# Dividing the adjacency stream at every 1024 columns in place of every two tiles

## What was changed

The stream of tiles 0 to 59 lies in five turns of the ring, of 15000 columns each. A turn is divided into 13 loads of 1024 columns and one of 1688; a load may hold the end of one tile and the start of the next. A tile's ScalarE instruction waits for every load that holds a part of it and that no earlier tile has waited for. A load waits until the last tile it touches may be overwritten. Semaphores for loads go from 12 to 13. The pieces of tiles 60 to 77 are loaded as before. The host lays the blocks out to match.

```diff
-SINGLES = 2
-LOADS = [(t,) for t in range(SINGLES)] + [(t, t + 1) for t in range(SINGLES, WHOLE_TILES, 2)]
-LOADS += [(i,) for i in range(WHOLE_TILES, N_PIECES)]
-LOAD_OF = [load for load, pieces in enumerate(LOADS) for _ in pieces]
-CUT = 256
+CHUNK = 1024
+Load = namedtuple("Load", "lo hi pieces")
+LOADS = []
+for turn_ in range(0, WHOLE_TILES, A_UNITS):
+    in_turn_ = min(A_UNITS, WHOLE_TILES - turn_) * USERS
+    cuts_ = [*range(0, in_turn_ - CHUNK, CHUNK), in_turn_]
+    for lo_, hi_ in zip(cuts_, cuts_[1:]):
+        LOADS.append(Load(lo_, hi_, range(turn_ + lo_ // USERS, turn_ + (hi_ - 1) // USERS + 1)))
...
+FIRST_LOAD = [min(n for n in range(N_LOADS) if i_ in LOADS[n].pieces) for i_ in range(N_PIECES)]
+LAST_LOAD = [max(n for n in range(N_LOADS) if i_ in LOADS[n].pieces) for i_ in range(N_PIECES)]
+LOAD_SEMS = 13
...
 def raw_freed(load):
-    last = LOADS[load][-1]
-    freed = pieces_before(last, raw_window(last))
-    if lies_in_stream(load) and load_span(load)[1] > (last % A_UNITS + 1) * USERS:
-        freed = max(freed, pieces_before(last + 1, A_UNITS))
-    return freed
+    last = LOADS[load].pieces[-1]
+    return pieces_before(last, raw_window(last))
...
-                sp.dma_start(a_ring[:, lo:hi], source).then_inc(a_in[load % A_UNITS], 16)
+                sp.dma_start(a_ring[:, lo:hi], source).then_inc(a_in[load % LOAD_SEMS], 16)
...
-                if X_LOAD in pieces:
+                if load == FIRST_LOAD[X_LOAD]:
...
-                    if LOAD_BEFORE[items] in pieces:
+                    if load == FIRST_LOAD[LOAD_BEFORE[items]]:
...
-                if TAIL_LOAD in pieces:
+                if load == LAST_LOAD[TAIL_LOAD]:
...
             def high_piece(i):
-                act.wait_ge(a_in[LOAD_OF[i] % A_UNITS], (LOAD_OF[i] // A_UNITS + 1) * 16)
+                for load in range(LAST_LOAD[i - 1] + 1 if i else 0, LAST_LOAD[i] + 1):
+                    act.wait_ge(a_in[load % LOAD_SEMS], (load // LOAD_SEMS + 1) * 16)
```

More of the change, by code:

```diff
@@ L54 @@
 FINISH_AFTER = (LAST_PIECE[0] + 1, LAST_PIECE[2], LAST_PIECE[2])
-SINGLES = 2
-LOADS = [(t,) for t in range(SINGLES)] + [(t, t + 1) for t in range(SINGLES, WHOLE_TILES, 2)]
-LOADS += [(i,) for i in range(WHOLE_TILES, N_PIECES)]
-N_LOADS = len(LOADS)
-LOAD_OF = [load for load, pieces in enumerate(LOADS) for _ in pieces]
-assert [i for pieces in LOADS for i in pieces] == list(range(N_PIECES))
 A_UNITS, HIGH_UNITS, LOW_UNITS = 12, 8, 6
@@ L66 @@
 SHRINK_FROM = 54
-CUT = 256
+CHUNK = 1024
[6 more added lines that the diff above has]
+        LOADS.append(Load(lo_, hi_, range(turn_ + lo_ // USERS, turn_ + (hi_ - 1) // USERS + 1)))
+for i_ in range(WHOLE_TILES, N_PIECES):
+    at_ = i_ % A_UNITS * USERS
+    LOADS.append(Load(at_, at_ + len(PIECES[i_].tiles) * sum(WIDTHS[b_] for b_ in PIECES[i_].banks), range(i_, i_ + 1)))
+N_LOADS = len(LOADS)
+FIRST_LOAD = [min(n for n in range(N_LOADS) if i_ in LOADS[n].pieces) for i_ in range(N_PIECES)]
+LAST_LOAD = [max(n for n in range(N_LOADS) if i_ in LOADS[n].pieces) for i_ in range(N_PIECES)]
+LOAD_SEMS = 13
 GROUP_SIZES = (GROUP_TILES,) * (TILES // GROUP_TILES)
@@ L133, in pitch @@
     return -(-cols // 64) * 64
[L136 to L154, removed]
 def load_cols(load):
-    lo, hi = load_span(load)
-    return hi - lo
+    return LOADS[load].hi - LOADS[load].lo
 def raw_at(i):
@@ L177, in raw_freed @@
 def raw_freed(load):
-    last = LOADS[load][-1]
-    freed = pieces_before(last, raw_window(last))
-    if lies_in_stream(load) and load_span(load)[1] > (last % A_UNITS + 1) * USERS:
-        freed = max(freed, pieces_before(last + 1, A_UNITS))
-    return freed
+    last = LOADS[load].pieces[-1]
+    return pieces_before(last, raw_window(last))
 BLOCK_AT = [sum(P * pitch(load_cols(load)) for load in range(n)) for n in range(N_LOADS + 1)]
-assert all(pieces[0] % A_UNITS + len(pieces) <= A_UNITS for pieces in LOADS)
-assert all(len(pieces) == 1 and piece_cols(PIECES[pieces[0]]) <= USERS for pieces in LOADS if pieces[0] >= WHOLE_TILES)
+assert WHOLE_TILES % A_UNITS == 0
 def product_cols(piece, tile, b):
@@ L260, in build @@
         item_in = [sem(f"item_in{s}") for s in range(ITEM_SLOTS)]
-        a_in = [sem(f"a_in{s}") for s in range(A_UNITS)]
+        a_in = [sem(f"a_in{s}") for s in range(LOAD_SEMS)]
         out_stored = sem("out_stored")
@@ L341, in load_pieces @@
             def load_pieces(load):
-                lo, hi = load_span(load)
+                lo, hi = LOADS[load].lo, LOADS[load].hi
                 if raw_freed(load):
@@ L345, in load_pieces @@
                 source = adj_blocks[BLOCK_AT[load]:BLOCK_AT[load + 1]].rearrange("(p c) -> p c", p=P)[:, 0:hi - lo]
-                sp.dma_start(a_ring[:, lo:hi], source).then_inc(a_in[load % A_UNITS], 16)
+                sp.dma_start(a_ring[:, lo:hi], source).then_inc(a_in[load % LOAD_SEMS], 16)
             sp.dma_start(first[:, :], first_cols).then_inc(first_in, 16)
-            for load, pieces in enumerate(LOADS):
-                if X_LOAD in pieces:
+            for load in range(N_LOADS):
+                if load == FIRST_LOAD[X_LOAD]:
                     sp.dma_start(xr[:, :], x_rows).then_inc(x_in, 16)
@@ L653 @@
         blocks = np.zeros(BLOCK_AT[-1], f)
-        for load, pieces in enumerate(LOADS):
-            lo, hi = load_span(load)
-            if lies_in_stream(load):
+        for load, (lo, hi, pieces) in enumerate(LOADS):
+            if pieces[0] < WHOLE_TILES:
                 turn = pieces[0] // A_UNITS * A_UNITS
```

## What the kernel has to compute

```python
h_user = jnp.maximum(_layernorm(x, axis=-1), 0.0)              # x: 10000 x 128
h = item_feat @ W_item.T + b_item                              # 10000 x 128
b = h_user @ W_user.T + b_user
out = x + jax.nn.relu(adj @ h + b)                             # adj: 10000 x 10000, fp32
```

## Where the time went without the edit

| what | value |
|---|---|
| time, median of 3 runs (lowest to highest) | 181.65 us (181.56 to 181.74) |
| profiled execution: its own time | 181.58 us |
| span of its slowest core | 179.9 us |
| TensorE busy | 166.3 us, 92% |
| VectorE busy | 144.7 us, 80% |
| ScalarE busy | 111.0 us, 62% |
| DMA queue q1, share of 16 engines | 94.1%, 56.59 MB |
| mean granted TensorE clock | 0.98 |

### One profiled run, no edit

One profiled execution on the slowest core, in us unless ns is written; L12 is line 12 of the kernel. 1 busy time (PEld: TensorE's weight loads), 2 busy tenths in 40 slices (PEclk: granted clock), 3 DMA queues, 4 the chain that ended last, 5 costly groups with the idle time before them and its releaser, 6 DMA issues.

```text
span 179.9 us, 2437 instructions; the slowest of 8 cores (178.4 to 179.9 us)
## 1 busy us (share of the span) xinstructions
PE 166.3 (92%) x898; PEld 140.6 (78%) x898; DVE 144.7 (80%) x154; ACT 111.0 (62%) x109; POOL 0.7 (0%) x6
## 2 busy tenths in 40 slices
PE   6539399999999999999999998999999999999992
PEld 4428288788888888888888886878888888889872
DVE  3358499779997997797959874998979999876792
ACT  3051574989394855658358627776576968666750
POOL 1000000000000000000000000000000000000000
PEclk9987969999999999999999999999999999999999
DMA  5999999999999999999999999999999999999822
GB/s 145 259 320 332 329 345 336 334 336 361 328 341 337 348 341 338 345 333 348 335 342 323 335 337 336 351 343 333 333 353 340 333 308 307 335 314 336 307 77 84
DMA packets 9883, 56.74 MB, mean 315 GB/s; under 512 B 1120, under 2 KB 1664, under 8 KB 6160
## 3 DMA queue, kind: packets, MB, share of 16 engines
q1 hardware_dynamic: 9872, 56.59, 94.1%
HBM read 55.95 MB, written 0.64 MB: 315 GB/s over the span
## 4 chain that ended last, share of the span: by engine, by line
PE 71%; DMA 19%; DVE 2%; issue 2%; SPq 2%; ACT 1%; DVEq 0%
PE sums L538 61%; DMA a_ring<-adj_blocks 19%; PE h_ps L531 8%; ACT high_ring L379 1%; PE sums L616 1%; DVE low_ring L442 1%; SPq L346 1%; DVE h_low L434 1%; DVE h_sum L427 1%; PE h_ps L571 0%; SPq L338 0%; SPq L353 0%; PE sums L610 0%; SPq L352 0%; SPq L351 0%
## 5 line engine op out<-in xcount | busy, mean ns | idle before, releaser
L442 DVE TENSOR_TENSOR low_ring<-a_ring,high_ring 128x1250 fp32r<-128x1250 f32 (+3 forms) x85 | 111.7, 1350 | 22.6 <-ACT high_ring L379 22.4
L379 ACT ACTIVATE high_ring<-a_ring 128x1250 fp32r<-128x1250 f32 (+3 forms) x85 | 95.0, 1157 | 49.3 <-DMA a_ring<-adj_blocks 49.0
L538 PE MATMUL sums<-high_ring,h_high 128*128 128x512 f32 (+1 forms) x234 | 60.7, 363 | 8.0 <-ACT high_ring L379 8.0
L538 PE MATMUL sums<-low_ring,h_high 128*128 128x512 f32 (+1 forms) x234 | 59.9, 361 | 0.3 <-DVE low_ring L442 0.3
L538 PE MATMUL sums<-high_ring,h_low 128*128 128x512 f32 (+1 forms) x234 | 59.4, 358 | 0.0
L538 PEld LDWEIGHTS sums<-high_ring,h_high 128*128 128x128 f32 x234 | 39.1, 191 | 14.9 <-issue 8.7
L538 PEld LDWEIGHTS sums<-low_ring,h_high 128*128 128x128 f32 x234 | 39.1, 192 | 8.7 <-DVE low_ring L442 1.8
L538 PEld LDWEIGHTS sums<-high_ring,h_low 128*128 128x128 f32 x234 | 39.0, 191 | 7.1
L531 PE MATMUL h_ps<-first,item_ring 128*128 128x128 f32 x144 | 19.1, 286 | 0.0
L531 PEld LDWEIGHTS h_ps<-first,item_ring 128*128 128x128 f32 x144 | 18.1, 202 | 0.6
L372 ACT ACTIVATE h_high<-h_sum 128x768 fp32r<-128x768 f32 x13 | 10.8, 833 | 12.4 <-DVE h_sum L427 12.4
(11 more groups left out here) (36 smaller groups left out, 21.0 us busy)
## 6 DMA issues: line engine op xcount, KB each, us to landing
a_ring<-adj_blocks SPq DMA_DIRECT2D x19, 1280.0 KB, 18.2
a_ring<-adj_blocks SPq DMA_DIRECT2D x18, 512.0 KB, 8.5
a_ring<-adj_blocks SPq DMA_DIRECT2D x5, 1228.0 KB, 18.4
a_ring<-adj_blocks SPq DMA_DIRECT2D x5, 1152.0 KB, 18.4
item_ring<-item_groups SPq DMA_DIRECT2D x6, 768.0 KB, 14.0
a_ring<-adj_blocks SPq DMA_DIRECT2D x5, 339.0 KB, 9.2
a_ring<-adj_blocks SPq DMA_DIRECT2D x2, 640.0 KB, 9.8
xr<-x_rows SPq DMA_DIRECT2D x1, 640.0 KB, 12.6
```

The lines of the kernel that those rows point to most:

```text
L379: nc.scalar.activation(ring(high_ring, HIGH_UNITS, i), raw(i), ACT.Copy).then_inc(high_done, 1)
L442: nc.vector.tensor_tensor(ring(low_ring, LOW_UNITS, i), raw(i), ring(high_ring, HIGH_UNITS, i).bitcast(F32), ALU.subtract).then_inc(low_do ...
L538: return nc.tensor.matmul(sums[b][:, 0:WIDTHS[b]], weights[:, at:at + HID], moving[:, lo:hi], start=start, stop=stop)
```

## On the chip

The kernel now needs 1.5% more time.

| | before | after |
|---|---|---|
| median of 4 runs (lowest to highest) | 181.69 us (181.56 to 181.80) | 184.25 us (184.09 to 185.12) |
| ratio of after to before, 95% interval | | 1.0149 (1.0129 to 1.0170) |
| profiled execution: its own time | 181.58 us | 185.12 us |
| span of its slowest core | 179.9 us (core 6) | 183.3 us (core 4) |

The kernel became slower by 2.56 us, 1.4% of the time before. The profiled execution of after is the longest of its four, 0.9 us above their median, so its slowest core overstates the change a little. Every execution behind the times of this document was in the chip's usual, faster state, but for one of the four of the kernel that issues each pair in two loads (251.97 us).

The account below looks back on a forecast made before the run. The prediction took the full DMA stream as the bound, with TensorE nearly as full: 2.5 us for smaller loads less some 1.3 us for finer arrivals gave +1.2 us, hence 182.8 us, range 181.0 to 185.0 us.

Parts of the forecast that it names:

- The DMA stream sets the pace: From slice 1 to about 171 us the DMA engines are full; ScalarE waits 49.0 us for a_ring in 37 waits.
- The stream ends up to 4.1 us later, taken as 2.5: Whole a_ring stream: 39 more loads cost up to 4.1 us; two other cores gave 1.0 and 2.7 us; 2.5 us taken.
- 0.1 us for each additional load: Upper cost of a small load, read from the late stage: 1.7 us for some 16 more loads than pairs needed.
- Finer arrivals give back 1.3 us: Tiles usable sooner at tile 2 and within pairs; some 1.3 us credited against the later stream end.
- the stall near 110 us: TensorE's wait of about 1 us for a tile there, expected to vanish once a pair's first tile needn't await its second.
- The early start: Tile 2 needs 4096 columns before it, no longer 5120, so it should arrive about 1.5 us earlier.
- The strongest way to the other side: The stream keeps its rate and the start gains: 180.9 us; any faster outcome together had chance 0.24.
- the dip of the late stage: Late loads by bank, rows of 4096 bytes and less, averaged 324 GB/s against 340 for paired loads.

## Afterwards

### Why the prediction had the direction and missed the size

The main cause: the DMA stream sets the end of the changed kernel, and cut into rows of 4096 bytes in place of about 10 KB it moves fewer bytes per second. Over eight cores the rate from 60 to 140 us fell from 338.5 to 333.2 GB/s, and from 0 to 165 us from 329.2 to 323.4. The last landing that ScalarE waits for in an unbroken last block of four conversions came at 170.7 us before (mean of eight cores) and at 173.4 after (mean of the seven cores that show that wait), 2.7 us later, and the time, that of the slowest core, grew by 2.56 us, from 181.69 to 184.25 us.

Point by point:

- **"The DMA stream sets the pace."** Right after the change. Before it, it held on half of the cores: on the other four TensorE had no wait behind the last landing and still had tiles in store. From the last landing that ScalarE waits for to the last operation it was 5.8 us before and 5.4 after in the mean over cores.
- **The stream ends up to 4.1 us later, taken as 2.5.** The size held: 2.7 us by the last landings, 2.9 us by the bytes missing at 165 us. That it was met so closely is in part luck: 2.5 was a choice among 4.1, 2.7 and 1.0 us, read from three cores, and it rests on the wrong unit.
- **0.1 us for each additional load.** The total held, the unit did not; 2.7 us over 39 loads is 0.07 us each. With the chunks moved two by two, 30 of the 39 added loads were gone and the kernel took 184.95 us. What counts is the number of rows, which in the change itself grows with the number of loads.
- **Finer arrivals give back 1.3 us.** This is the step that failed: the term was too large. The prediction saw that "these gains return little while the stream ends later" and that TensorE had only some 0.6 us of slack, and then subtracted 1.3 us from 2.5 all the same. What came back is at best some 0.4 us: in the one profiled execution of each kernel the last operation starts 2.3 us later over eight cores (176.5 to 178.8 us) where the last landing is 2.7 us later. By the tails that is TensorE's store of tiles being used up, and no finer arrival. Of the two gains named, the stall near 110 us did go away (TensorE busy 20.00 of 20 us from 100 to 120 us on the slowest core, 19.02 before). The early start did not come: TensorE's unbroken run of products even began 1.3 us later over eight cores (3.2 us on the slowest), because x was now issued ahead of the load that completes tile 1, where the prediction had only looked at tile 2. Neither shows in the time. With x moved behind tile 1, so that this run began 0.9 us earlier than before the change, the kernel took 184.30 us, and TensorE was busy 78.6 of the 80 us from 60 to 140 us, where it was 79.7 after the change. What TensorE gains early it waits for later; with the queue full, the last bytes do not come sooner. Without this term the prediction would have read 2.5 for the measured 2.56 us.
- **The strongest way to the other side, that the dip of the late stage had other causes.** It did not happen: the stream did not keep its rate. What share of that dip is due to row size was not tested by itself. With four of the five turns divided by columns the kernel took 184.00 us at 329.1 GB/s; with one of the five it took 182.38 us at 337.0 GB/s.

How a row costs. The records of single DMA packets, eight cores together, of the kernel before (4096 bytes: both kernels):

```
bytes of a packet   median ns   0.0368 x bytes + 8.3
10240               385         385
 5120               196         197
 4096               159         159
 2712               108         108
```

The medians lie on a line with about 8.3 ns that do not depend on the length. 4992 data packets more x 8.3 ns / 16 engines = 2.6 us, and 624 small ones x 9 ns / 16 = 0.35 us: 2.9 us together, by the medians, beside 2.7 to 2.9 us measured. The means are longer (481 ns at 10240 bytes before, 196 ns at 4096 bytes after), so packets also wait for something else. By the means, 196 x 2.5 = 490 ns is 1.8% above 481, beside the 1.6% by which the rate fell, and the packets of the divided tiles took 1.8 us per engine more, 2.1 us with the small ones. Both sums come near the loss, and neither shows that the constant is its cause. Shown is that the loss follows the rows, not the loads (184.95 us with 30 loads fewer) and not the pitch (185.10 us with the rows 4352 bytes apart in DRAM); other addresses of the blocks were not tried. Taking away the 480 small packets of 30 loads, with the chunks moved two by two, should have given 0.3 us by the same account, and no run shows that: that kernel was not faster.

### What to carry to other kernels

Where the DMA queue is full from start to end and the consumers keep up with it, only the bytes and the time per byte move the end: compute the last landing first, and give no credit for earlier arrivals in between, unless the queue runs dry there. Look at every core for which limit ends it: here TensorE and the stream were nearly equal before, and the slowest core alone did not show it. Compare such kernels by GB/s over all cores, not by the DMA share, which is full in both. Long rows are worth keeping: here rows of 4096 in place of about 10 KB cost 1.4% of the time. The one division that kept them whole, by halves of the partitions, took 247.93 us, so it is no way out.

### What the runs showed of the hardware beyond that

With each load of a pair of tiles issued as two of 64 partitions, the kernel took 247.93 us. The full queue ran at 231 GB/s and not 338.5 (eight cores, 60 to 140 us), and the packets of 10240 bytes took 726 ns in the median and not 385, while the 4096-byte packets of the 128-partition loads in the same run took 159 ns as ever. The Trainium skill (SBUF — State Buffer, "Door 1: The DMA port swizzle") says that the bandwidth depends on how many of 16 SBUF ports the partitions reach; by its mapping partitions 0 to 63 reach the eight even ones. With its 435.2 GB/s for 16 ports (DMA: Bandwidth & Descriptors, "Where 436 GB/s comes from") that would be 218 GB/s for eight, an estimate from the two pages; the trace's 231 GB/s is near it, 6% above. That two DMA engines then share a port would fit the packet time, 1.9 times as long, but it is an inference; no run here took the ports by themselves.
